# A graph network layer on one core: self-loops taken out of the row gathers and applied from the node tile

**Trace summary.** One profiled execution on the slowest core, in us unless ns is written; L12 is line 12 of the kernel. 1 busy time (PEld: TensorE's weight loads), 2 busy tenths in 40 slices (PEclk: granted clock), 3 DMA queues, 4 the chain that ended last, 5 costly groups with the idle time before them and its releaser, 6 DMA issues.

```text
span 2104.0 us, 32480 instructions
## 1 busy us (share of the span) xinstructions
PE 1605.3 (76%) x7579; PEld 1241.2 (59%) x7580; DVE 861.9 (41%) x3288; ACT 558.6 (27%) x1580; POOL 1573.1 (75%) x1672
## 2 busy tenths in 40 slices
PE   3878777777777777777777878787778777777876
PEld 3656565555655555656565656565656655565655
DVE  5334343434343434343434434343434343434345
ACT  3322222222222222222222222222222222222222
POOL 7777777777777777777777777777777777777774
PEclk9877776676767676767676776767676767676767
DMA  6222222222222222222222222222222222222221
GB/s 114 54 58 60 58 61 57 60 57 60 57 60 57 59 60 58 60 57 60 57 60 57 60 58 60 57 60 57 60 58 61 57 60 57 60 57 59 59 58 44
DMA packets 91709, 125.42 MB, mean 60 GB/s; under 512 B 33338, under 2 KB 65120, under 8 KB 91696
## 3 DMA queue, kind: packets, MB, share of 16 engines
q0 software_dynamic: 53152, 108.96, 19.8%
q1 hardware_dynamic: 35182, 16.29, 3.0%
q10 hardware_dynamic: 3362, 0.01, 0.2%
HBM read 118.74 MB, written 6.40 MB: 59 GB/s over the span
## 4 chain that ended last, share of the span: by engine, by line
POOL 42%; issue 27%; DMA 13%; PE 11%; ACT 5%; ACTq 1%; POOLq 0%; DVE 0%; DVEq 0%
POOL rows L424 42%; DMA rows<-in_x_dram,idx 13%; PE agg L1008 6%; ACT sums L530 3%; PE msg L1021 2%; ACT idx L497 1%; PE gates L1042 1%; PE gates L1038 1%; PE msg L1018 0%; DMA round_dst<-in_dst_dram 0%; ACT agg L522 0%; ACTq L486 0%; PE cnt L996 0%; POOLq L443 0%; ACTq L488 0%
## 5 line engine op out<-in xcount | busy, mean ns | idle before, releaser
L424 POOL DMA_INDIRECT rows<-in_x_dram,idx x1644 | 1553.7, 945 | 505.1 <-issue 467.5
L1008 PE MATMUL agg<-onehot,rows 128*128 128x128 f32 x3288 | 820.0, 377 | 316.4 <-DMA rows<-in_x_dram,idx 299.8
L1008 PEld LDWEIGHTS agg<-onehot,rows 128*128 128x128 f32 x3288 | 581.5, 243 | 501.6 <-issue 473.8
L530 ACT ACTIVATE sums<-agg 128x512 f32<-128x512 f32 x293 | 173.2, 591 | 1057.8 <-PE agg L1008 1057.8
L818 DVE TENSOR_TENSOR t_rh<-rz,gates 128x128 f32<-128x128 f32 x96 | 27.6, 288 | 684.8 <-ACT rz L566 684.8
L1021 PE MATMUL msg<-sums,w_type 128*128 128x192 f32 x1568 | 293.3, 344 | 0.0
L1021 PEld LDWEIGHTS msg<-sums,w_type 128*128 128x128 f32 x1568 | 288.2, 209 | 0.0
L996 PE MATMUL cnt<-node_mask,type_mask 128*128 128x16 bf16 x1661 | 177.6, 181 | 140.6 <-issue 134.5
L766 DVE TENSOR_TENSOR onehot<-type_f,codes 128x768 f32<-128x768 f32 (+1 forms) x293 | 264.4, 902 | 0.0
L996 PEld LDWEIGHTS cnt<-node_mask,type_mask 128*128 128x128 bf16 x1661 | 136.4, 98 | 213.2 <-issue 185.0
L522 ACT ACTIVATE agg<-zeros_f 128x512 f32<-128x512 f32 x294 | 176.6, 601 | 9.2
(11 more groups left out here) (145 smaller groups left out, 955.0 us busy)
## 6 DMA issues: line engine op xcount, KB each, us to landing
rows<-in_x_dram,idx POOLq DMA_INDIRECT x1644, 2.5
x_next<-in_x_dram SPq DMA_DIRECT2D x97, 64.0 KB
out_dram<-out_tile SPq DMA_DIRECT2D x97, 64.0 KB
dst_rows<-in_dst_dram SPq DMA_DIRECT2D x1, 704.0 KB
src_rows<-in_src_dram SPq DMA_DIRECT2D x1, 704.0 KB
type_rows<-in_edge_type_dram SPq DMA_DIRECT2D x1, 704.0 KB
w_type<-in_L_gnn_message_W_dram SPq DMA_DIRECT2D x1, 512.0 KB
rows_second<-in_x_dram,idx_second POOLq DMA_INDIRECT x17, 2.5
```

Of the source, the lines that this page charges most:

```text
L424: nc.gpsimd.indirect_dma_start(out=rows[:, k, :], out_offset=None, in_=x[:, :], in_offset=bass.IndirectOffsetOnAxis(ap=idx[:, k:k + 1], ax ...
L530: read = nc.scalar.activation(sums[:, :, c, :], agg[c][:, :].rearrange("p (n t) -> p t n", t=TYPES), ACT.Copy)
L1008: last = nc.tensor.matmul(agg[c][:, ds(offs[k] * TYPES, CODES)], (rows_second if second else rows)[:, START[c] + k, :], onehot[c][:, k, :] ...
```

**Old kernel.**

| what | value |
|---|---|
| median time | 2105.37 us |
| the profiled execution, its own time | 2105.9 us |
| its span in the profile | 2104.0 us |
| GpSimd busy | 1573.1 us (75%) |
| TensorE matmul busy | 1605.3 us (76%) |
| VectorE busy | 861.9 us (41%) |
| ScalarE busy | 558.6 us (27%) |
| chain of waits: GpSimd, issue, DMA, TensorE | 42%, 27%, 13%, 11% |

**Computes.**

```python
all_msgs = jnp.einsum('nh,thd->ntd', h, message_W) + message_b   # 8 types
msg = all_msgs[src, edge_type]
messages = jax.ops.segment_sum(msg, dst, num_segments=num_nodes)
gi = messages @ gru_w_ih.T + gru_b_ih
gh = h @ gru_w_hh.T + gru_b_hh
r, z = sigmoid(i_r + h_r), sigmoid(i_z + h_z)
n = tanh(i_n + r * h_n)
out = layernorm(h + (1.0 - z) * n + z * h)
```

**Patch.** The first ten rounds stay as they are (170 tiles of 128 edges, 17 a round). The other 190,740 edges are laid out as 118 rows of 1620 edges. In each row VectorE drops every self-loop that is not the first or last edge of its node: an edge is packed into one 32-bit word, and seven stages of predicated copies move the kept words to the front, by 1, 2, 4, ... 64 places. A row then has 12 tiles, and the rounds have 16 (6, 5, 5). The type of a dropped loop travels with the edge in front of it, is counted beside the types of the edges, and becomes a one-hot of (type, node) in `loops_T`. From round 10 TensorE spreads that over the partitions, VectorE multiplies it by the transposed x of the node tile, and the product goes as 128 further columns into the eight products with the weights. A last round of 6 tiles makes 99 rounds. 170 + 1414 = 1584 tiles are gathered. The second path, taken when the data don't fit the layout, doesn't run here.

```diff
+    EARLY = 10
+    EARLY_GROUPS = (6, 6, 5)
+    ROW_TILES = 12
+    ROW_EDGES = 1620
+    GROUPS = (6, 5, 5)
+    ROUND = 16
+    APPLIED = 3 * WINDOW
+    TURNED = APPLIED + HID
...
             flag = load_flag(pool)
             with pool.If(flag):
-                with pool.Fori(2, NODE_TILES - 1) as due:
-                    for c in range(3):
-                        pool.wait_ge(fits_ready, 1)
-                        gather_group(due, c)
-                for c in groups_of(last=True):
-                    gather_group(NODE_TILES - 1, c)
+                pool.wait_ge(src_ready, 3)
+                for r in range(2, EARLY):
+                    for c, n, start in groups(r):
+                        gather_early(r, c, n, start)
+                gather_packed(1)
+                with pool.Fori(2, ROUNDS - EARLY) as due:
+                    gather_packed(due)
+                gather_packed(ROUNDS - EARLY, 1)
...
+            def pack(name, make, width=6 * PIECE, size=PIECE, one_by_one=False):
+                base = AT[name] - 6
+                for i in range(6):
+                    a, b = i * size, width if i == 5 else (i + 1) * size
+                    wait_used(dve, packing, base + i if one_by_one and i else base - 6 + min(i + 2, 6) if base else 0)
+                    make(i, a, b).then_inc(packing, 1)
...
+            def add_loops(r):
+                nodes = first_nodes(r)
+                dve.wait_ge(counts_copied, r + 1)
+                for c, node in enumerate(nodes):
+                    ins = nc.vector.tensor_tensor(loops_T[:, ds(node, WINDOW)], loops_T[:, ds(node, WINDOW)],
+                                                  counts[0:2 * TYPES, c, :], ALU.add)
...
+            def loop_x(j, h):
+                dve.wait_ge(x_turned_ready, j + 1)
+                dve.wait_ge(spread_done[h], j - (EARLY - 2))
+                dve.wait_ge(applied, j + 1)
+                nc.vector.tensor_tensor(
+                    sums[:, 4 * h:4 * h + 4, APPLIED:TURNED], turn[:, :].rearrange("p (t n) -> p t n", t=4),
+                    x_turned[:, :].unsqueeze(1).broadcast_to([P, 4, P]), ALU.mult).then_inc(loop_x_ready[h], 1)
...
+            def move_words(stage):
+                d = 1 << stage
+                if stage == 0:
+                    dve.wait_ge(carried, 16)
+                pack(f"moves{stage}", lambda i, a, b: nc.vector.tensor_scalar(
+                    moves_row[:, a:b], word_row[:, a:b], 1 << (SHIFT + stage), None, ALU.bitwise_and))
+                pack(f"moved{stage}", lambda i, a, b: nc.vector.copy_predicated(
+                    word_row[:, a:b], moves_row[:, a + d:b + d], word_row[:, a + d:b + d]),
+                    ROW_EDGES - d, one_by_one=True)
...
+            def prepare(r):
+                if r == 1:
+                    dve.wait_ge(type_in, ROW_DMAS * 16)
+                    take_shifts()
+                elif r == 2:
+                    make_words()
+                elif 3 <= r <= 5:
+                    move_words(2 * r - 6)
+                    move_words(2 * r - 5)
+                elif r == 6:
+                    move_words(6)
+                    take_src()
+                elif r == 7:
+                    take_fields()
+                    take_nodes()
+                elif r == EARLY - 1:
+                    number_packed()
...
             def round_(r):
-                masks(r, 1)
+                make_onehot(r, 1)
                 if since(r, LAG + 1):
                     finish_pre(r - LAG - 1)
-                masks(r, 2)
-                add_messages(r - 1)
+                make_onehot(r, 2)
...
+                if since(r, EARLY - 1):
+                    add_loops(r)
+                if since(r, 1):
+                    add_messages(r - 1, msg)
+                if since(r, EARLY + 1):
+                    make_messages(r - LAG, r)
+                if since(r, EARLY):
+                    loop_x(r - 1, 0)
                 if since(r, LAG + 1):
                     finish_out(r - LAG - 1)
-                masks(r + 1, 0)
-                if not since(r, 2):
+                if since(r, EARLY):
+                    loop_x(r - 1, 1)
+                if isinstance(r, int) and r == 1:
                     split_bias()
+                if not since(r, EARLY):
+                    prepare(r)
+                small_masks(r + 1)
+                make_onehot(r + 1, 0)
...
+            def apply_weights(r):
+                loops_too = since(r, EARLY)
+                pe.wait_ge(sums_copied[2], r + 1)
                 pe.wait_ge(counts_copied, r + 1)
                 wait_used(pe, added, r)
...
+                if loops_too:
+                    wait_loops(r)
+                cols = TURNED if loops_too else APPLIED
                 for t in range(TYPES):
...
+                    nc.tensor.matmul(msg[:, 0:cols], w_type[:, t, :], sums[:, t, 0:cols], start=t == 0, stop=False,
+                                     skip_group_check=True)
...
+            def spread_loops(r, h):
+                pe.wait_ge(loops_ready, r - (EARLY - 1))
...
+                for t in range(4):
+                    last = nc.tensor.matmul(turn[:, t * P:(t + 1) * P], spread[:, 4 * h + t, :], loops[:, :], start=True, stop=True)
+                last.then_inc(spread_done[h], 1)
```

More of the change, by code:

```diff
@@ L91, in gnn_kernel @@
[L91 to L101, removed]
+        src_T = sb("src_T", [P, TILES], I32)
@@ new lines, in gnn_kernel, with part @@
+        src_e, dst_e, type_e = [early_rows(n).bitcast(I32).rearrange("p (b e) -> p b e", e=P) for n in range(3)]
+        src_f, type_f, rel_f = [early_rows(n).rearrange("p (b e) -> p b e", e=P) for n in range(3, 6)]
+        work = sb("work", [P, WIDE + 4 * PART], I32)
+        def part(n):
+            a = WIDE + (n - 1) * PART
+            return work[0:ROWS, 0:WIDE] if n == 0 else work[0:ROWS, a:a + PART]
+        dst_row, src_row, type_row, keep_row, moves_row = [part(n) for n in range(5)]
@@ new lines, in gnn_kernel @@
+        word_row = src_row
+        src_words, rel_words, type_words, next_words = [part(n).bitcast(F32) for n in range(4)]
+        keep_f, moves_f = part(3).bitcast(F32), part(4).bitcast(F32)
+        shift_words = moves_row
+        loops_T = work[0:2 * TYPES, WIDE:WIDE + ACC_ROWS // 2].bitcast(BF16)
+        assert ACC_ROWS // 2 <= 4 * PART
+        first_packed = work[0:1, 0:PACKED_COLS]
+        dst_before = sb("dst_before", [P, 1], I32)
+        row_first = sb("row_first", [P, 1])
+        row_kept = sb("row_kept", [P, 1])
@@ L298, in load_flag, with early, groups, column @@
                                   skip_runtime_bounds_check_because="it is a product of comparisons")
[L300 to L305, removed]
+        def early(r):
+            return isinstance(r, int) and r < EARLY
+        def groups(r):
+            if early(r):
+                return tuple((c, EARLY_GROUPS[c], EARLY_START[c]) for c in range(3))
+            return tuple((c, GROUPS[c], START[c]) for c in range(1 if isinstance(r, int) and r == LAST else 3))
+        def column(r, start):
+            return r * EARLY_ROUND + start if early(r) else r * ROUND + (COLUMN + start)
+        def packed(r, start):
+            return r * ROUND + (start - EARLY * ROUND)
         def since(r, first):
             return not isinstance(r, int) or r >= first
+        def of(j):
+            return int(isinstance(j, int) and j == NODE_TILES - 1)
         def each_round(engine, body):
-            for r in range(LAG + 2):
+            for r in range(EARLY + 1):
                 body(r)
-            with engine.Fori(LAG + 2, NODE_TILES - 2) as r:
+            with engine.Fori(EARLY + 1, LAST) as r:
                 body(r)
-            body(NODE_TILES - 2)
         def each_node_tile(engine, body):
@@ new lines, in line, with load_early @@
+            def line(values, a, b):
+                return values[a:b].rearrange("(p c) -> p c", p=1)
+            def load_early(tile, values, block, done):
+                n = min(P, EARLY_TILES - block * P)
+                sp.dma_start(tile[0:n, block, :],
+                             values[block * P * P:(block * P + n) * P].rearrange("(p e) -> p e", e=P)).then_inc(done, 16)
+            whole, rest = ROWS - 1, EDGES - ROW_REST
+            def load_rows(tile, values, done):
+                sp.dma_start(tile[LOOSE:whole, 0:ROW_EDGES], rows_of(values, LOOSE, whole)).then_inc(done, 16)
+                with nc.allow_non_contiguous_dma(reason="the edge that follows each row, once"):
+                    sp.dma_start(tile[0:whole, ROW_EDGES:ROW_EDGES + 1],
+                                 values[EARLY_EDGES + ROW_EDGES:EDGES:ROW_EDGES].rearrange("(r c) -> r c", c=1)).then_inc(done, 16)
+                sp.dma_start(tile[whole:ROWS, 0:ROW_REST], line(values, rest, EDGES)).then_inc(done, 16)
@@ new lines, in _ @@
+            sp.dma_start(dst_row[LOOSE:whole - 1, ROW_EDGES:WIDE], rows_of(dst, LOOSE + 1, whole)[:, 0:OVER]).then_inc(dst_in, 16)
```

(191 more changed lines are left out.)

1063 lines of the change are left out of this document (604 added, 459 removed).

**Forecast.** GpSimd's stream of row gathers alone was taken to bind the main loop. 2105 - 96 (fewer gathers) + 20 (packing, early rounds) + 3 (last round) = 2032 us, 8 in 10 between 2011 and 2062.

**Outcome.** Change in run time: +30.3%.

The changed kernel takes 2744.46 us (median of 8 runs, 2739.62 to 2745.76), the kernel before 2105.49 us: a ratio of 1.3031, 95% interval 1.3016 to 1.3045. It is 639 us slower.

A forecast was written before the change was run, and what follows sets the result against it.

The forecast's parts named there:

- What bounded the kernel before: Main loop: GpSimd's row gathers alone bind, one every 1.25 us; 1661 at 1.247 us are 2071 of 2104 us.
- 96 us for 77 gathers fewer: GpSimd's gather stream: 1584 gathers remain; 77 fewer at 1.247 us each take away 96 us if the stream stays unbroken.
- That still fits in 20 us, so I expect TensorE to use up slack and not to bind: TensorE's round: about 14 us plus at most 3.7 for columns and about one for spreads, within 20.0 us of gathers.
- The 14 us: TensorE's whole round before the change, with data at hand and the clock full, read from 56.15 to 70.02 us.
- Giving back 20 us in the early rounds: First eight rounds: some 65 us of VectorE packing under gathers may cost 10 to 40 us; 20 taken, late flag included.
- 3 us for the last round: Last round: only six gathers to hide the work of the round before it, costing 3 us.
- The way to a slower kernel that the forecast named: TensorE, in order, waits each round for VectorE's scaled x and ScalarE's copies; 22.5 us rounds end near 2250 us; slower 0.05.
- the break-even at 21.7 us a round: TensorE's round: needing more than 21.7 us instead of 20 was taken to make the kernel slower.

**Why the prediction was wrong.**

**What bounded the kernel before: right.** The forecast had GpSimd's gathers set the time, 1.25 us apart and hardly ever late (35.8 us of waits for indices in the whole span). With two of VectorE's steps moved and nothing else, the changed kernel takes 2056.75 us against 2105.7 of the kernel before, and its 16 gathers take 20.2 us a round, where sixteen at the bare distance take 20.0.

**96 us for 77 gathers fewer: right in size, but the gain was conditional.** At 1.249 us each they are 96.2 us in the balance of the changed kernel and of that with the two moves. The condition, "as long as the stream stays unbroken", is what failed.

**"That still fits in 20 us, so I expect TensorE to use up slack and not to bind": this step failed.** It added up TensorE's work, 14 us a round plus up to 4.7 us. The total was on the safe side: one round of the changed kernel (1501.36 to 1528.67 us, 27.31 us) less TensorE's waits in it of 7.35, 0.73 and 2.42 us leaves 16.8 us. The step left out that TensorE, which takes its instructions in order, had been given new waits for VectorE: in mid-round, before the transpose of x and the spread of the loops, and ahead of the weight products. Before the change TensorE's transpose asked for nothing of VectorE, and that VectorE made its additions late in the round cost nothing. On VectorE both answers stood behind steps that need TensorE's own results of the same round: the additions behind the gate step, whose sigmoid ScalarE makes after the first group's sums, and the second scaled x behind the layer norm chain, whose tanh comes after the second group's. The round became a ring of 27.4 us, and the indices, and with them the gathers, followed it.

The 14 us had been misread as well, though that did not cause the miss. The stretch that they come from, 56.15 to 70.02 us of the kernel before, ran at a mean granted clock of 0.88 and not at the full one, held waits of 0.66 and 1.98 us, and no product for the gates, the first of which comes at 76.40 us. The round behind it, gates included, took 11.7 us (70.02 to 81.74).

```profile
61.14 0.69 PE L996 MATMUL cnt<-node_mask,type_mask 128*128 128x16 bf16 x5 [0.66 <-issue]
...
65.23 0.59 PE L1018 MATMUL msg<-counts,b_type 128*128 128x192 f32 x2 [1.98 <-ACT agg L522]
...
76.40 0.38 PE L1037 MATMUL gates<-bias_parts,rows 128*128 128x512 bf16 x1
```

**The main cause is the new waits of TensorE met by VectorE's old order, and this is shown.** Moving the additions ahead of the gate step and the second scaled x ahead of the layer norm chain, with all work and all waits kept, brought the kernel from 2744 to 2057 us. The additions alone gave 2120 us, the scaled x alone 2406 us. Leaving the loops' 128 columns out of the products, all waits kept, gave 2525 us: the work on the ring costs about its own length, 2.4 us a round, and does not explain the other 5. The transpose's wait comes from a PSUM bank shared with the messages; the Trainium skill (PSUM — Partial Sum Buffer, "PSUM bank collisions raise a hardware error") has it that TensorE may not write a bank while VectorE reads the same partitions of it, whatever the columns, so that the wait cannot simply be dropped. No run here shows such a collision. But the bank is not the whole cause either: with the messages' addition alone moved ahead, the transpose was free, TensorE stood 4.86 us for the loops in its place, and the kernel took 2408 us.

**Giving back 20 us in the early rounds: too little, 46.9 us.** Two things make it up. The first 170 gathers took 178.7 us themselves, where they took 163.6 before: 15 us for the packing, near the 20 forecast. Two gathers of 8.90 and 5.42 us instead of 0.94 are most of it, and most of the others beside the pieces took only 0.1 to 0.25 us more. (The forecast took all pieces to have two inputs in SBUF; 12 of the 30 passes have one.) The other 32 us are waits: GpSimd stood still six times, for 3.4 to 10.6 us, where the kernel before had one such wait of 2.9 us. The early rounds did not stay as they were: TensorE's transpose had moved into mid-round and into the messages' bank there too. With the additions moved ahead, the 171st gather starts at 238.9 us instead of 269.5, and only one wait of 4.65 us is left.

**3 us for the last round: too little, 26.8 us,** and 13.9 us with the two moves. Behind the last gather the changed kernel runs 47.6 us, the kernel before 20.8. No run took that stretch apart, and its cause stays open.

**The way to a slower kernel that the forecast named** was TensorE, in order, waiting for VectorE's scaled x and ScalarE's copies. That is the right mechanism, but it named only one of the waits, and not the additions, which cost more. It was sized at 22.5 us a round, where the round took 27.4, and given 1 chance in 20. It also put the break-even at 21.7 us a round, which its own figures do not give: a gain of 73 us over 89 rounds leaves 0.8 us each, 20.8 us a round. The program held the answer: the order of VectorE's round, read against each new wait of TensorE, closes the ring before any time is known.

**What to carry to other kernels.**

When a change gives an in-order engine a new wait in mid-round, its busy time says nothing about whether it fits: list each new wait, find the producer in the other engine's program order, and follow what stands in front of it, back to whether that needs this round's results of the waiting engine. If it does, the round can't be shorter than that ring. Steps whose inputs are ready belong ahead of steps that wait: here two moves in one engine's program, no work saved, were worth 688 us and turned +30% into -2.3%.

**What the runs showed of the hardware.**

- The length of a wait did not decide TensorE's clock behind it. In the changed kernel, the first 1.84 us of the weight products, behind a wait of 2.41 us, ran at a granted clock of 0.50 (1.2 GHz). With only the second scaled x moved ahead of the layer norm chain, the same stretch, behind an idle time of 1.34 us, ran at 1.00 (2.4 GHz). But with only the loops' addition moved ahead it ran at 1.00 too, behind a wait of 3.09 us. In all three TensorE had been idle for over 5 us earlier in the round. The clock is worth much here: with the scaled x moved, a product took 434 ns on average instead of 537, and 16 x 103 ns in 88 rounds is 145 us of the 339 us that the move saved. The three lines are of these kernels in this order (stretch, its length, busy time of each engine, then the clock):

```profile
1501.36:1503.20 1.84, 1.84 (x4) 1.24 (x5) 1.84 (x7) 0.00 (x0) 1.53 (x2) 0.50 0.53 143
```

```profile
1500.39:1502.23 1.84, 1.84 (x7) 1.36 (x8) 1.57 (x9) 0.00 (x0) 1.42 (x2) 1.00 0.24 65
```

```profile
1521.81:1523.65 1.84, 1.84 (x7) 1.37 (x8) 1.84 (x7) 0.00 (x0) 1.53 (x2) 1.00 0.50 143
```

- A gather can be held for the length of a run of short VectorE operations with two inputs in SBUF, but is not always. This gather of the changed kernel lasted through four passes of six pieces, and the six kernels made from it have one like it, of 8.55 to 9.62 us. The same kind of piece just ahead (L873) and further on (L1114 to L1120) went with gathers of only 1.1 to 1.2 us:

```profile
12.90 2.19 DVE L873 SCALAR_TENSOR_TENSOR work<-work 118x270 f32<-118x270 int32 x6
12.97 1.19 POOL L575 DMA_INDIRECT rows<-in_x_dram,src_T  x1 [0.30 <-issue]
...
15.47 2.17 DVE L886 TENSOR_TENSOR work<-work 118x270 f32<-118x270 int32 x6
15.87 8.90 POOL L575 DMA_INDIRECT rows<-in_x_dram,src_T  x1 [0.30 <-issue]
17.58 2.17 DVE L888 SCALAR_TENSOR_TENSOR work<-work 118x270 f32<-118x270 f32 x6
19.68 2.17 DVE L891 SCALAR_TENSOR_TENSOR work<-work 118x270 f32<-118x270 f32 x6
21.78 2.17 DVE L894 SCALAR_TENSOR_TENSOR work<-work 118x270 f32<-118x270 f32 x6
```

  The Trainium skill (SBUF — State Buffer, "Who interferes with whom") says that a VectorE instruction with two SBUF inputs contends with GpSimd instructions that read SBUF. The gather of 8.90 us agrees with that, the ones of 1.1 us don't by themselves, and what tells the two apart stays open.
- Additions into a window whose place comes from a register wait on VectorE while the register is loaded: 0.62 us before the loops' additions and 1.25 us before the messages' behind them in each round. Such a load takes 0.30 us in the trace (line L997), and 6% of the changed kernel's chain of waits lies in these loads.
